# An attention and feed-forward block: the order of two small groups of Pool operations in the seventh slot

## The diff under test

In slot 6 Pool calls the split of the first half's maxima ahead of the factors of the second normalisation. The four split operations and the five operations of the factors are the same, and so is everything ahead of and behind the two.

```diff
                 for slot in range(SLOTS):
                     if slot == 0 and b:
                         split_maxima(it, it - 2, 1)
+                    if slot == 6 and m:
+                        split_maxima(it, it - 1, 0)
                     if slot == 6 and c:
                         normalise2(it - 3)
-                    if slot == 6 and m:
-                        split_maxima(it, it - 1, 0)
                     if slot == 8 and c:
```

## The computation

```python
def attn(x):                                   # 16 heads of 8, one shared key and value head
    latent = x @ Wc_down
    q = (latent @ Wq_up).reshape(B, T, 16, 8)
    kv = latent @ Wkv_up
    k, v = kv[..., :8], kv[..., 8:]
    att = einsum('bthd,bsd->bhts', q, k) / sqrt(8)
    att = softmax(where(causal, att, -inf))
    return einsum('bhts,bsd->bthd', att, v).reshape(B, T, 128) @ Wc_proj

def ffn(x):                                    # 8-bit activations, ternary weights
    scale = maximum(act_scale, 1e-5)
    x_dq = clip(round(x / scale), -127, 127) * scale
    return einsum('bsi,oi->bso', x_dq, ternary_weight - 1.0) + bias

x = x + attn(layernorm(x))
x = x + ffn(layernorm(x))
```

## Where the time went without the edit

| what | value |
|---|---|
| time, median of 3 runs | 664.43 us (661.08 to 667.23) |
| time of the profiled execution | 662.45 us |
| span of the profiled execution | 660.7 us |
| TensorE matmul busy | 591.8 us (90%) |
| TensorE weight loads busy | 320.4 us (48%) |
| VectorE busy | 495.8 us (75%) |
| ScalarE busy | 444.0 us (67%) |
| Pool busy | 453.3 us (69%) |
| chain that ended last, by engine | PE 30%, POOL 26%, ACT 14%, SPq 12%, issue 9%, DMA 4%, DVE 3% |

### Its profile

The page is one execution under the profiler, slowest core; times in us unless marked ns, Lnnn a source line. Parts: engine busy times, 40 slices in busy tenths (PEclk is TensorE's granted clock), DMA queues, the critical chain, the costliest instruction groups (busy, mean ns, idle before and its releaser), DMA issues.

```text
span 660.7 us, 13592 instructions
## 1 busy us (share of the span) xinstructions
PE 591.8 (90%) x4808; PEld 320.4 (48%) x4808; DVE 495.8 (75%) x1259; ACT 444.0 (67%) x894; POOL 453.3 (69%) x638
## 2 busy tenths in 40 slices
PE   3469999999899999999999989999999999999960
PEld 1225455555455555555555545555554555554320
DVE  5267767887788888888888878888888887878123
ACT  3113766877768786777768676777767687767741
POOL 2332757868687777868697867868696876858652
PEclk9976999999999999999999989999999999999996
DMA  4462130414132231414141221404141222200100
GB/s 97 118 150 65 30 108 8 130 19 119 35 89 64 50 87 37 119 19 127 27 114 40 76 61 28 126 19 131 23 118 36 73 57 47 82 18 19 35 17 16
DMA packets 83892, 43.48 MB, mean 66 GB/s; under 512 B 30672, under 2 KB 83728, under 8 KB 83728
## 3 DMA queue, kind: packets, MB, share of 16 engines
q1 hardware_dynamic: 82752, 42.34, 25.4%
q10 hardware_dynamic: 1072, 0.27, 0.2%
HBM read 8.66 MB, written 4.19 MB: 19 GB/s over the span
## 4 chain that ended last, share of the span: by engine, by line
PE 30%; POOL 26%; ACT 14%; SPq 12%; issue 9%; DMA 4%; DVE 3%; ACTq 1%; POOLq 0%; DVEq 0%
POOL probs L851 14%; PE pv_ps L414 11%; ACT probs L553 10%; PE max_ps L441 7%; SPq L310 5%; PE score_ps L392 4%; DMA q_rows<-m_parts 3%; SPq L296 3%; POOL ln L820 3%; POOL kf L893 2%; DVE neg_max L677 1%; ACT xqT L622 1%; POOL k L891 1%; PE score_ps L395 1%; PE aux_ps L423 1%
## 5 line engine op out<-in xcount | busy, mean ns | idle before, releaser
L677 DVE TENSOR_REDUCE neg_max<-max_ps 128x1 f32<-128x352 f32 (+15 forms) x768 | 377.2, 525 | 110.2 <-PE max_ps L441 107.0
L553 ACT ACTIVATE probs<-score_ps 128x512 f32<-128x512 f32 x640 | 345.7, 605 | 118.4 <-PE score_ps L392 100.7
L851 POOL TENSOR_SCALAR_AFFINE_SELECT probs<-probs 128x512 f32<-128x512 f32 x256 | 277.8, 1100 | 130.4 <-ACT probs L553 130.2
L441 PE MATMUL max_ps<-k_max,q_rows 104*128 104x32 bf16 (+15 forms) x1024 | 243.0, 303 | 13.5 <-DVE neg_max L677 8.3
L414 PE MATMUL pv_ps<-probs,v_ones 128*32 128x512 f32 (+3 forms) x2048 | 178.5, 443 | 11.3 <-POOL probs L851 5.3
L441 PEld LDWEIGHTS max_ps<-k_max,q_rows 104*128 104x128 bf16 x1024 | 123.0, 149 | 131.3 <-DVE neg_max L677 81.9
L392 PE MATMUL score_ps<-q_rows,k_rows 107*128 107x512 bf16 x256 | 87.6, 385 | 6.4 <-DMA q_rows<-m_parts 6.2
L414 PEld LDWEIGHTS pv_ps<-probs,v_ones 128*32 128x32 f32 x2048 | 47.9, 109 | 77.5 <-issue 58.6
L395 PE MATMUL score_ps<-q_rows,k_rows 107*128 107x384 bf16 x256 | 77.4, 328 | 2.3 <-ACT probs L553 2.2
L396 PE MATMUL score_ps<-q_rows,k_rows 107*128 107x128 bf16 x256 | 55.7, 218 | 0.0
L399 PE MATMUL score_ps<-q_rows,k_rows 107*128 107x256 bf16 x256 | 40.9, 273 | 0.6 <-ACT probs L553 0.2
(11 more groups left out here) (89 smaller groups left out, 526.5 us busy)
## 6 DMA issues: line engine op xcount, KB each, us to landing
q_rows<-q SPq DMA_DIRECT2D x144, 128.0 KB
xa<-in_L_attn_x_dram SPq DMA_DIRECT2D x16, 256.0 KB, 4.9
xr<-in_L_attn_x_dram SPq DMA_DIRECT2D x64, 64.0 KB, 2.4
out_dram<-o_sb SPq DMA_DIRECT2D x64, 64.0 KB, 2.1
k_max<-kf SPq DMA_DIRECT2D x16, 144.0 KB
k_max<-kf SPq DMA_DIRECT2D x16, 108.0 KB
q_rows<-one_hot SPq DMA_DIRECT2D x3, 512.0 KB, 5.3
q_rows<-m_parts SPq DMA_DIRECT2D x96, 8.0 KB, 2.6
```

Of the source, the lines that this page charges most:

```text
L441: s = pe.matmul(max_ps[:, k % 3, n * width:n * width + width], half[:, i:8 * T:NTILE], k_max[ring][0:K_MAX, n64, PAIR * second:PAIR * seco ...
L553: act.activation(probs[kind][:, 512 * n:512 * n + 512], score_ps[:, (ring + chunk) % 3], ACT.Exp, scale=SCALE).then_inc(exp_done, 1)
L677: dve.tensor_reduce(neg_max[:, p, tiles[0]:tiles[0] + n], src, AX_X, ALU.max, negate=True).then_inc(max_done, 1)
L851: pool.affine_select(out=v, in_=v, compare_op=ALU.is_ge, fill=0.0, base=0, pattern=[[0, 4], [1, TQ], [TQ, 8]], channel_multiplier=-1).then ...
```

## Forecast, written ahead of the run

TensorE is busy for 90% of the span, but waits between Pool, ScalarE and TensorE set the pace around the seventh slot. 664.4 + 19 - 6 - 4 gives 673 us, 8 in 10 between 664 and 681 us.

## Timing with the edit

New time over old: 1.0127, so slower.

The changed kernel took 672.43 us (median of 4 runs, 672.01 to 673.62), beside 664.97 us (median of 4) for the kernel before: a ratio of 1.0127 with an interval of 1.0082 to 1.0173. It is slower by 7.5 us; the interval leaves 5.5 to 11.5 us. Each ratio in this text is formed from the fast runs of both kernels and not from the two medians beside it; left out of it as slow are, in the experiments, runs of 670.91 and 3000.81 us of the kernel before and one of 955.36 us of the kernel with z behind the exponentials and Pool's old order. The profiled execution has a span of 670.6 us, 9.9 us above the one of before.

The account below looks back on a forecast made before the run.

Parts of the forecast that it names:

- The main cause: Pool, seventh slot: factors finish about 1.2 us later; ScalarE already waits for them before z in 15 of 16 turns.
- the delay: Exponentials behind z, TensorE's next scores and Pool's next selection come up to 1.2 us later; sixteen turns make 19 us.
- The gain on the other side: Maxima's three DMAs: earlier splits bring at most about 0.4 us at the transfer, as the queue is still busy.
- TensorE's waits for the maxima's transfer: TensorE's 5 waits for the split maxima, 6.2 us in all, are covered by the delay; 6 us taken off.
- VectorE getting ahead while the others stand: VectorE catches up during a stall, cutting TensorE's 81.9 us of waits for it at weight loads; 4 us taken off.

## Review

### Why the prediction was right, and which of its terms was wrong

**The main cause, as forecast.** The kernel takes 672.43 us for 664.97 us because ScalarE's urgent exponentials stand behind work that needs factors which Pool now makes later. The change puts four split operations ahead of the second normalisation's factors on Pool, and ScalarE was already waiting for those factors. The prediction took them for about 1.2 us of work; the rows that it names give 1.27 us. ScalarE's wait ahead of z (the activations that use the factors) grew from 10.6 to 27.6 us over the kernel, 0.25 to 1.45 us in a typical turn, and the undisturbed turn from 36.16 to 37.33 us. Three runs show that this is the cause. With z put behind the four exponentials of its slot on ScalarE, the late factors hold up nothing, and the two orders of Pool take 666.39 and 666.67 us. With only three of the four splits ahead of the factors, ScalarE waited 1.09 us and a turn took 36.97 us, though the maxima were complete no earlier than before the change.

**Why a small delay of ScalarE was passed on in full.** The prediction put the delay at up to 1.2 us a turn on the path. It was 1.17, if the turns that no other stall disturbs are compared. Behind the first two blocks of z stand two exponentials, a score matmul needs the first of them to have emptied its PSUM bank (in the turn looked at, 1.02 us of wait after the change, none before), and Pool's next selection needs the second (0.84 us). The Trainium skill says on the page "Perfetto Trace Analysis", in the section "Tensor Engine Instruction (MATMUL, LD_WEIGHTS)", that ScalarE, VectorE and GpSimd are strictly first in, first out. The trace agrees for ScalarE: the scores of the two exponentials had been written by 273.12 and 273.56 us, and neither exponential started before the z that was waiting until 273.95 us.

**The gain on the other side, forecast as near nothing.** The splits ended 2.3 us ahead of the factors, but the sync engine's queue was still issuing copies of the keys and a load of x, and sent the maxima 2.8 us behind the last split. With the maxima sent ahead of that load, about 0.6 us sooner, the changed order still took 671.32 us (ratio 1.0103 to the kernel before). That the earlier splits are worth next to nothing, at most 0.4 us at the transfer in the prediction, held.

**What was given back: one term too small, the other absent.** Sixteen turns of 1.17 us are 18.7 us; the medians differ by 7.5 us and the two profiled spans by 9.9 us. The prediction took off 6 us for TensorE's waits for the maxima's transfer and 4 us for VectorE getting ahead while the others stand.

- The first, the waits for the maxima's transfer, is there, and the stalls are longer than the waits. Over eleven steady turns, from 123.05 to 528.48 us, the kernel before takes 405.4 us where eleven of 36.16 us are 397.8: 7.7 us of stalls, of which 7.1 us lie in the four turns in which TensorE waited for the maxima, 4.9 us of waiting in all. The changed kernel takes 411.1 us for the same eleven. So the 12.9 us of the late factors (11 times 1.17) cost 5.6 us. The delay gives the transfers time: in the turn followed above the first of them starts 1.56 us behind the start of z before and 0.42 us behind it after, while TensorE asks for the maxima 6.8 us behind it in both, and its waits fall from 6.2 to 0.6 us over the kernel. It is the delay that does this and not the earlier split. Where three splits stood ahead, the waits fell to 1.6 us though the maxima were complete as late as ever; where z stood behind the exponentials, they were 3.9 us with the old order of Pool and 3.8 us with the changed one.
- The waits themselves are only part of a stall. In the kernel before, the windows around the longest one (us, busy time and count of each engine, granted clock, DMA share, GB/s) read:

```profile
386.00:388.40 2.40, 0.32 (x4) 0.11 (x3) 2.19 (x4) 1.05 (x3) 2.21 (x3) 0.98 0.24 67
388.40:390.00 1.60, 1.60 (x7) 0.47 (x11) 0.21 (x1) 0.98 (x2) 0.92 (x1) 0.50 0.00 0
390.00:392.00 2.00, 2.00 (x18) 0.71 (x11) 0.38 (x1) 0.10 (x1) 0.00 (x0) 0.57 0.03 8
```

TensorE was busy for 0.32 of 2.4 us while it waited, and then ran at a granted clock of 0.50, its level of 1.2 GHz, for most of the next 3.6 us. The turn took 39.90 us, 3.7 more than an undisturbed one, for a wait of 2.08 us. Another wait of 1.56 us, at 167.64 us, was followed by no lower clock, and its turn took 1.7 us more. With the maxima sent ahead of the load of x there was a wait of 1.51 us that a lower clock did follow, and that turn took 3.2 us more (39.32 us). From these two the clock's part in such a stall is about 1.4 us (an estimate). The windows behind the wait of 1.51 us:

```profile
347.50:349.50 2.00, 2.00 (x11) 0.64 (x15) 0.97 (x2) 1.08 (x2) 1.51 (x1) 0.61 0.02 4
349.50:351.50 2.00, 2.00 (x16) 0.77 (x9) 0.60 (x1) 0.18 (x1) 0.00 (x0) 0.54 0.00 0
```

- The second, VectorE getting ahead, didn't happen. TensorE's waits for VectorE at its weight loads stayed at 81.5 us for 81.9. VectorE did not use the stall to get ahead; it waited for TensorE instead, 116.4 us for 107.0.

In the profiled pair 8.8 us were given back (18.7 for sixteen turns less 9.9), 7.2 of them in the eleven steady turns (12.87 less 5.63); the other 1.6 us lie in the first and last turns and weren't followed. The prediction's 10 us for the two terms came near that by a term that was too small and one that was not there, so that it hit the median within 1 us is in part luck. That the late factors cost more than the net result fits the pair with the maxima sent first: 657.43 us (ratio 0.9926 to the kernel before) with the old order of Pool, 671.32 us (ratio 1.0103) with the changed one. That would be 1.8% instead of 1.3%, but the intervals don't separate the two; in the profiled executions the eleven steady turns differ by 8.0 us there and by 5.6 us here.

**What stays open.** The kernel with three splits ahead had a ratio of 1.0125 (1.0088 to 1.0162) where its turns would make about 1.008. Two waits for the maxima, 2.2 us in all, were left with the old order of Pool when the load of x no longer stood ahead of them.

### What to carry to other kernels

When two independent groups of operations stand next to each other on one engine, look for who waits for the end of each: here a wait of 0.25 us that came back in every turn marked the group that had to stay first, while an early finish was worth nothing as its consumer, a DMA queue, was busy for longer. If work that needs a late input stands ahead of urgent work in another engine's fixed order, moving it behind can take the delay off the path; here that had a price of its own, 0.4 us a turn. And a loss on the path can hide a second one: measure the spacing of the turns, not only the end.

### What the runs showed of the hardware

The issue of a small transfer doesn't say when it lands. The 8 KB transfers of maxima took 2.6 us from issue to landing in the median of the kernel before, but up to 5.5 us, in the turn where TensorE waited longest. With the 256 KB load of x put behind them the median fell to 2.3 us, but the longest did not get shorter; the chain of waits shows one transfer on its way for 5.75 us:

```profile
341.62 5.75 DMA q_rows<-m_parts
```

The Trainium skill says on the page "DMA: Bandwidth & Descriptors", in the section "Queues, rings and completion order", that each DMA engine takes a ring's descriptors in ring order. The run with the load of x put behind the maxima fits it: its waits for them were 2, where there had been 5, and its ratio was 0.9926. The longest transfers there have another cause, which no run shows.

The other thing that I had not priced is the clock: 2.4 us in which TensorE was nearly idle were followed by 3.6 us at a granted clock of 0.50 to 0.57 in the kernel before. In the changed kernel ScalarE's steady delay leaves TensorE idle for about 1 us in each turn, and its granted clock is 1.00 in all but one of the stretches of 10 us from 120 to 600 us. The one, 0.83 from 190 to 200 us, had a clock of 0.52 from 196 to 198 us with TensorE busy throughout the 2 us ahead of it, so an idle stretch is not the only thing that the clock falls behind; and that turn took 37.35 us like the others.
